# The gated expert bias of a mixture-of-experts layer: its product moved from GpSimd to ScalarE

**Profiler page.** The page is one execution under the profiler, slowest core; times in us unless marked ns, Lnnn a source line. Parts: engine busy times, 40 slices in busy tenths (PEclk is TensorE's granted clock), DMA queues, the critical chain, the costliest instruction groups (busy, mean ns, idle before and its releaser), DMA issues.

```text
span 287.5 us, 9274 instructions
## 1 busy us (share of the span) xinstructions
PE 275.7 (96%) x3414; PEld 225.8 (79%) x3414; DVE 231.0 (80%) x548; ACT 146.6 (51%) x334; POOL 177.8 (62%) x216
## 2 busy tenths in 40 slices
PE   8999899999999999999999999999979999999995
PEld 3778779897989888897989777854658888788785
DVE  0196849898989989797989897856888979989982
ACT  0155273848476565657484625314665556554330
POOL 0234454757677675957575725321588898988991
PEclk9999999999999999999999999999999999999999
DMA  5799403030301113030000010000012222222222
GB/s 190 237 408 371 138 3 121 3 120 1 115 10 53 70 16 108 2 121 5 24 2 26 2 25 2 23 21 0 12 49 72 62 62 62 64 72 68 58 57 64
DMA packets 13148, 21.00 MB, mean 73 GB/s; under 512 B 4106, under 2 KB 10582, under 8 KB 12850
## 3 DMA queue, kind: packets, MB, share of 16 engines
q1 hardware_dynamic: 9672, 17.56, 18.3%
q0 software_dynamic: 2160, 2.39, 3.6%
q10 hardware_dynamic: 1274, 0.48, 0.7%
HBM read 16.09 MB, written 4.31 MB: 71 GB/s over the span
## 4 chain that ended last, share of the span: by engine, by line
PE 51%; DVE 27%; ACT 10%; issue 9%; DVEq 1%; ACTq 0%; POOL 0%; POOLq 0%
PE turn_ps L962 6%; PE att_ps L962 5%; PE score_ps L682 5%; PE work_ps L948 4%; PE score_ps L948 4%; PE att_ps L792 4%; DVE row_max L1059 4%; ACT k_x L544 4%; PE work_ps L741 4%; PE score_ps L762 3%; DVE v_bd L1049 3%; DVE row_sum L1071 3%; PE work_ps L691 3%; DVE early L1270 2%; DVE prob L1064 2%
## 5 line engine op out<-in xcount | busy, mean ns | idle before, releaser
L414 POOL TENSOR_TENSOR prob<-prob,inv_sum 128x444 f32<-128x444 f32 x32 | 29.8, 932 | 43.8 <-DVE inv_sum L1076 43.8
L489 POOL DMA_INDIRECT staged<-h_rows,row_i x27 | 34.1, 1264 | 8.3 <-issue 6.9
L549 ACT ACTIVATE prob<-prob 128x444 f32<-128x444 f32 x32 | 18.4, 573 | 40.5 <-DVE prob L1064 40.5
L1272 DVE TENSOR_TENSOR early<-hid,early 128x333 f16<-128x333 f32 x54 | 34.4, 637 | 1.9
L1270 DVE CAST early<-hid 128x333 f16<-128x333 f32 x54 | 29.1, 538 | 5.7 <-ACT hid L658 5.1
L741 PE MATMUL work_ps<-qkv_hl,xn_room 128*128 128x192 f16 x320 | 30.1, 246 | 0.0
L704 PE MATMUL work_ps<-tok_hl,x_room 128*128 128x192 f16 x324 | 29.7, 246 | 0.0
L962 PE MATMUL turn_ps<-w_hl,early 128*128 x252 | 26.0, 247 | 2.2 <-DVE early L1272 1.4
L704 PEld LDWEIGHTS work_ps<-tok_hl,x_room 128*128 128x128 f16 x324 | 27.3, 98 | 0.1
L741 PEld LDWEIGHTS work_ps<-qkv_hl,xn_room 128*128 128x128 f16 x320 | 26.1, 98 | 1.4 <-issue 0.2
L962 PEld LDWEIGHTS turn_ps<-w_hl,early 128*128 128x128 f16 x252 | 20.7, 98 | 6.8 <-issue 2.8
(11 more groups left out here) (136 smaller groups left out, 593.4 us busy)
## 6 DMA issues: line engine op xcount, KB each, us to landing
early<-in_x SPq DMA_DIRECT2D x11, 666.0 KB, 4.2
staged<-in_w SPq DMA_DIRECT2D x1, 2304.0 KB
out<-staged SPq DMA_DIRECT2D x75, 30.0 KB
staged<-in_w SPq DMA_DIRECT2D x1, 1728.0 KB
h_rows<-h SPq DMA_DIRECT2D x10, 144.0 KB
early<-in_tok_w SPq DMA_DIRECT2D x1, 576.0 KB, 4.4
early<-in_w_in SPq DMA_DIRECT2D x1, 576.0 KB, 4.1
staged<-h_rows,row_i POOLq DMA_INDIRECT x27, 3.6
```

Source lines behind the costliest of these rows:

```text
L414: pool.tensor_tensor(pr, pr, inv_sum[i % 2][:].unsqueeze(2).broadcast_to([128, HEADS, TOK]), ALU.mult).then_inc(prob_ready, 1)
L489: pool.indirect_dma_start(h_slot[:, t, :], None, h_rows[:], bass.IndirectOffsetOnAxis(ap=row_i[:, t:t + 1], axis=0), bounds_check=ROWS - 1 ...
L1272: dve.tensor_tensor(hl, hid[m % 2][:], hh, ALU.subtract).then_inc(hid_low, 1)
```

**Old kernel.**

| | before |
|---|---|
| median of 3 runs | 288.95 us |
| the profiled execution, its own time | 289.48 us |
| its span | 287.5 us |
| TensorE (PE) busy | 275.7 us (96%) |
| VectorE (DVE) busy | 231.0 us (80%) |
| ScalarE (ACT) busy | 146.6 us (51%) |
| GpSimd (POOL) busy | 177.8 us (62%) |
| product bias x gate, GpSimd L504 | 27 times, mean 527 ns |
| addition to the gathered rows, GpSimd L508 | 27 times, mean 720 ns |
| `take`, VectorE L1278 | 27 times, mean 408 and 407 ns by bank |

**Computes.**

```python
scores = softmax(mean(x, axis=1) @ Wg.T)          # x: (64, 37, 192), layer-normed h
sel = top_1(scores)
hid = gelu(x @ W1[sel] + b1[sel])                 # 192 -> 768
y = hid @ W2[sel] + b2[sel]                       # 768 -> 192
h = h + y * scores[sel]                           # so h + gate * b2[sel] + gate * (hid @ W2[sel])
```

**Patch.** ScalarE writes `gated_b2` with an activation (Copy, scaled by the tile's gate), for tile `j * 3 + m // 2` right behind the gelu of each odd chunk `m`. GpSimd keeps the gathers and the additions.

```diff
@@ gpsimd
-            expert_regs = [pool.alloc_register(f"pool_expert{i}") for i in range(BLOCKS)]
-            pool.wait_ge(sources_ready, 2)
-            e = experts(pool, expert_regs, 0)
             pool.wait_ge(rows_ready, 3)
             pool.wait_ge(h_stored, 16 * H_STORES)
             pool.wait_ge(w_low, NS * W_GROUPS)
             for t in range(GATHERS):
                 gather_h(t)
             for t in range(STILES):
-                if t >= 2:
-                    pool.wait_ge(bias_added, t - 1)
-                pool.tensor_tensor(gated_b2[t % 2][:], b2_sb[:, at(e[t // BT] * DIM, DIM)],
-                                   gate_row[:, t:t + 1].broadcast_to([SR, DIM]), ALU.mult).then_inc(bias_gated, 1)
                 pool.wait_ge(bias_gated, t + 1)
@@ scalar
+            def gate_bias(t, e):
+
+                act.wait_ge(rows_ready, 3)
+                if t >= 2:
+                    act.wait_ge(bias_added, t - 1)
+                act.activation(gated_b2[t % 2][:], b2_sb[:, at(e * DIM, DIM)], ACT.Copy, scale=gate_row[:, t:t + 1])\
+                    .then_inc(bias_gated, 1)
+
@@ for j in range(BLOCKS): for m in range(FM):
                     gelu(j, m, e[j])
                     if m % 2 == 0 and j + 2 < BLOCKS:
                         to = (j + 2) * BI + m // 2 * TI
                         sort(range(to, to + TI))
+                    if m % 2 == 1:
+                        gate_bias(j * BT + m // 2, e[j])
```

**Outcome.** The edit cost 0.53% of the run time.

| | before | after |
|---|---|---|
| median of 15 runs each | 289.54 us | 291.33 us |
| ratio, 95% interval | | 1.0053 (1.0041 to 1.0064) |
| the profiled execution, its own time / its span | 289.48 / 287.5 us | 291.44 / 289.5 us |
| TensorE busy | 275.7 us | 276.4 us |
| VectorE busy | 231.0 us | 218.0 us |

The kernel became slower by half a per cent, 1.5 us by the ratio, although VectorE and GpSimd together worked 22.2 us less. The 15 times of the changed kernel lie in two groups: seven from 290.23 to 290.75 us and eight from 291.33 to 291.44. The profiled execution belongs to the upper group.

A forecast was written before the change was run, and what follows sets the result against it. TensorE was taken to bound the kernel after 216 us, so only an earlier stall in the expert stage's first two blocks could move the end. Sum: 288.95 + 1.65 - 0.2 = 290.4 us, range 288.9 to 291.4.

The forecast's parts named there:

- After 216 us TensorE bounds the kernel, so relief elsewhere is worth nothing there.: After 216 us TensorE is busy 14.00 of 14.00 us; GpSimd and VectorE relief is worth nothing there.
- ScalarE has room for the work.: ScalarE, about half busy, takes 27 products from GpSimd; the work itself fits.
- The estimate of 0.35 us for one: On ScalarE, one product of 192 elements was estimated at 0.35 us, from 573 ns for 444 elements.
- The product of tile 2 waits for the addition of tile 0, which stands behind four gathers.: On ScalarE, between gelu (0, 5) and gelu (1, 0), the product waits for GpSimd's addition, ending near 212.25 us.
- Gelu (1, 0) begins at 212.6, VectorE then splits three chunks (a copy and a subtraction each) in 3.5 us and takes tile 0 out of PSUM, and TensorE resumes at 217.15.: Early expert stage: gelu (1, 0) moves from 209.70 to 212.6 us, TensorE's resumption from 215.51 to about 217.15.
- The loss until TensorE resumes: Early expert stage: TensorE resumes at about 217.15 instead of 215.51 us, a loss of 1.65 us.
- The pairs run shorter and give 0.2 us back.: VectorE's copy and subtraction pairs run shorter without a GpSimd product beside them, returning perhaps 0.2 us.

**Why the prediction was right, and where its sum was off.**

**The main cause is the wait that came with the product's new place.** Shown by one run: with four buffers for the gated bias instead of two, and the rest of the change kept, the kernel took 289.26 us, a ratio to the kernel before of 0.9996 (0.9984 to 1.0008), against 1.0053 with two buffers. And by its dose: with five gathers ahead of the first addition instead of four, ScalarE waited 3.86 us instead of 2.35, TensorE 3.60 instead of 2.09, and the kernel took 293.42 us.

Step by step (gelu (1, 0) is the gelu of the first hidden chunk of block 1; a take is VectorE's reading of a finished tile out of PSUM):

- *After 216 us TensorE bounds the kernel, so relief elsewhere is worth nothing there.* Nothing measured speaks against it. VectorE's busy time fell by 13.0 us and GpSimd's by 9.2. From TensorE's resumption to the end of the last take the kernel before took 69.62 us; with four buffers for the gated bias, which has all of this relief and kept the clock at 1.00 there, 69.56. With TensorE kept busy through its wait it was 69.13, but with the 27 activations added to the kernel before, and no relief at all, 68.94. So some tenths of a microsecond differ from kernel to kernel, and no run shows that they come from the relief.
- *ScalarE has room for the work.* Right. The 27 activations alone, added to the kernel before, gave 288.38 us, ratio 0.997. The estimate of 0.35 us for one was low, 0.44 measured, which changed nothing: gelu (1, 0) began 0.36 us after the product.
- *The product of tile 2 waits for the addition of tile 0, which stands behind four gathers.* Right. The addition was forecast for about 211.5 to 212.25 us and ran from 211.26 to 211.85, in 592 ns rather than 740.
- *Gelu (1, 0) begins at 212.6, VectorE then splits three chunks (a copy and a subtraction each) in 3.5 us and takes tile 0 out of PSUM, and TensorE resumes at 217.15.* Right: 212.31, 3.54 us (212.87 to the take at 216.41), 216.88, in a trace whose stage starts 0.19 us earlier. The loss until TensorE resumes was 1.56 us by the traces, 1.65 by the sum.
- *The pairs run shorter and give 0.2 us back.* This term failed. The three pairs took 3.54 us, just the 3.5 that the means of before gave. They were shorter than the same three of the kernel before (4.38 us), but the sum had started from the shorter means, so nothing was left to subtract.
- *Missing from the sum: the clock.* In the profiled execution TensorE's granted clock was 0.50 to 0.56 from 218 to 221 us, about 1 us after it had resumed from 2.09 us of idleness. With eight filler matmuls in the wait it stayed at 1.00 and the rest of the stage was 1.07 us shorter. The Trainium skill, "TensorE: Matmul & The Clock Gate", Part 1, says the array's clock has two levels, 1.2 and 2.4 GHz, and that the level follows how busy TensorE has recently been; the trace agrees, with 0.50 after the wait and 1.00 with the filler. It is not in every execution: one run of the changed kernel, at 290.47 us, had a granted clock of 1.000 throughout.

In the profiled executions the changed kernel took 2.14 us more from the first expert matmul to the end of the last take: 1.56 until TensorE resumed and 0.58 behind it, where the clock's 1.07 is offset by about 0.5 whose cause is not shown. The forecast had 1.45 us, and the ratio gives 1.5. The step that carries it, the wait, was forecast well; that the total agrees so closely is partly luck, as the sum left out a clock term larger than the 0.2 us that it did subtract, and the measured times come from runs with that term and at least one without. Whether the two groups of times (seven of 15 runs at 290.23 to 290.75 us, eight at 291.33 to 291.44) are this and nothing else is not shown. The 291.33 us itself lies 0.9 above the forecast 290.4 partly because the kernel before, timed again beside it, had a median of 289.54 and not 288.95.

**What to carry to other kernels.**

Moving an operation to an engine with spare time moves its waits too: before counting its nanoseconds, write down what stands behind it in the new engine's program order, and when its semaphore is first met. Here GpSimd met the semaphore for free, as it did the addition itself, while ScalarE had to stand still for it once, at the start of the pipeline. Two more buffers (1,536 bytes in each of 114 partitions) removed the whole loss, so a buffer count that was enough for one engine has to be looked at again when the writer changes.

**What the runs showed of the hardware that was not expected.**

- An idle gap of TensorE can cost more than its length: after 2.09 us of waiting, three microseconds at the lower clock followed in the profiled execution, worth 1.07 us by the trace of a kernel with filler matmuls in the gap. Another run of the same kernel showed no lower clock at all (1.000, 290.47 us), so it does not follow each time. After a wait of 0.53 us in the kernel before, the clock stayed at 1.00.
- VectorE's copy of 128x333 f32 to f16 took between 315 and 997 ns in the kernel before (median 468), and between 314 and 975 after the change (median 337). GpSimd's addition of 114x192 took 592 to 944 ns. The Trainium skill, "GPSIMD Engine Reference", section Specifications, says that GpSimd's interfaces to SBUF are shared with VectorE, with contention where VectorE reads two inputs from SBUF or runs in a two-port mode. The trace of the changed kernel agrees, and in these rows the one that began second was the one that took longer: the addition at 244.55 us began 0.02 us after VectorE's two-input subtraction and took 0.93 us, the subtraction 0.51; the addition at 213.29 began 0.14 us before a subtraction and took 0.59 us, the subtraction 0.84. The first addition, with VectorE idle, took 0.59 us.
- A kernel with 27 useless activations ran 0.3% faster than the same kernel without (ratio 0.9954 to 0.9986). Moving the start of some instructions by tenths of a microsecond can thus be worth as much as the change studied here; which of them matters stays open.
- An activation (Copy, scale from a column of a tile) of 114x192 f32 took 443 ns, more than a line through the other ScalarE copies gives (288 ns for 111 elements, 573 for 444: 357 ns for 192, an estimate).
